# Summing the row offsets of a chunk with 14 identity products of 98 columns in place of 7 of 196

## Chip, cores and metric

The kernel runs on one core of one Trainium2 chip. The metric is the time of one launch in device microseconds; shown are the median of three runs and one execution taken by the hardware profiler.

## What is computed

A graph layer is followed by a feed-forward layer with top-1 routing over 8 experts, for 12,500 nodes of 256 features and 200,000 edges sorted by `src`:

```python
support = layernorm(x) @ W
msgs = support[dst] * edge_weight[:, None]
x = x + segment_sum(msgs, src, 12500)
# then: x = x + top-1 expert FFN(layernorm(x)), 8 experts, capacity 1.25*T/E
```

The change lies in the first stage, where the kernel sorts the edges into buckets, one bucket for each block of 128 source nodes (98 blocks).

## The kernel before

**Stages.** The program is written by hand for each engine, with semaphores. It has five stages: a preparation; the *sort* (functions named `sort_chunks` on TensorE and VectorE, `support` on ScalarE); the *messages* (gather and scale rows, scatter them into DRAM); the *sums* of the buckets; routing and the experts. The sort also computes the product of the normed `x` with `W`, one block of 128 nodes at a time, since that work is independent of the edges.

**Chunks.** The edges are cut into 112 chunks of 14 x 128. `ohb[:, i, t, :]` is the one-hot row (98 wide, fp16) of edge (partition, t) of chunk `i`: it has a one in the column of the edge's bucket. The ring holds 16 chunks; 16 chunks are a sweep, 8 chunks a *half sweep*, and there are 14 half sweeps. Below, a chunk is called by its place `k` (0 to 7) in its half sweep. For each chunk:

- VectorE writes the one-hots (L858, two chunks at a time in k = 0 to 3), for the half sweep after this one.
- TensorE counts them per bucket with 14 matmuls of 98 columns (`prefix`, L1548; two chunks' worth in each of k = 0 to 3), ScalarE takes the result (`upto`, L1330).
- `starts` (L1579, L1580) puts the bucket's first free row for each partition into PSUM, and ScalarE takes it to SBUF (`start_h`, L1365).
- VectorE multiplies the one-hots by these starts (L945), writes `ridge` (L950), and later reads the sums of the chunk before (`zread`, L919).
- TensorE makes 4 small products from `ridge` (L1631), and then **the sum of offsets** (L1639): the product `ohb` is zero but in one of 98 columns, and its sum over the 98 columns is wanted for each of the 14 edges of a partition. The matmuls multiply by the identity `ident_h`, so that they only add: 7 slices of `ohb`, each 14 x 14 (edge, columns), are accumulated in one PSUM bank, and `zread` adds the 14 columns that are left.

**What sets the order.** Each engine runs its instructions in the order in which they are written. On TensorE a chunk is: `starts` of the next chunk, `x_times_w` (L1596), `prefix`, `x_transpose` (L1588), `prefix`, then L1631, which waits for `ridge`, then L1639, which waits for the product (semaphore `b_prod`) and for the read of the chunk two back. `x_times_w` waits for ScalarE to have taken the product before it (`sout` L1355, `swhole` L1356). On VectorE a chunk is: one-hots (k below 4), product L945, `ridge` L950, `zread` of the chunk before, and in k = 4 to 7 the statistics of the next 7 blocks of `x` (L967, L971, L973) and the bookkeeping of bucket sizes (`count_rows` L880 to L885 in k = 5, `place_buckets` L891 to L899 in k = 6, `take_step` L903 and `norm_scale` L815, L817 in k = 7). `place_buckets` needs a product of TensorE (L1561) and `take_step` another (L1566). In the last half sweep there are no one-hots, statistics or bookkeeping left.

After the last chunk VectorE makes tables from `zsel` (L982 to L999), and its first step of the messages (L1023) also waits for the last store of `support` to DRAM.

Of the kernel before, what the change touches and what calls it, by code (L numbers as in the profile page):

```python
# [5 lines left out]
def bass_gnn_then_top1_ffn(  # L6
# [22 lines left out]
    ALU = mybir.AluOpType  # L29
    ACT = mybir.ActivationFunctionType  # L30
    AX = mybir.AxisListType
# [15 lines left out]
    GB = 7  # L47
# [5 lines left out]
    CT = 14  # L53
# [57 lines left out]
    with ctx:  # L111
# [3 lines left out]
        def sem(name):  # L115
            return ctx.enter_context(nc.semaphore(name))
# [54 lines left out]
        def sb_in(stack, name, shape, dt=f32):  # L171
            return stack.enter_context(nc.sbuf_tensor(name, shape, dt))
# [39 lines left out]
        ohb = sb_in(front, "ohb", [P, SWEEP, CT, BLOCKS], f16)  # L212
        start_h = sb_in(front, "start_h", [P, 2, BLOCKS], f16)
        upto = sb_in(front, "upto", [P, SWEEP, BLOCKS], f16)
        ident_h = sb_in(front, "ident_h", [P, P], f16)
# [65 lines left out]
        ps = ctx.enter_context(nc.psum_tensor("ps", [P, 8, 512], f32))  # L281
# [38 lines left out]
        b_zread = sem("b_zread")  # L320
# [89 lines left out]
        def since(eng, semaphore, count):  # L410

            if isinstance(count, int) and count <= 0:
                return
            eng.wait_ge(semaphore, count)
# [378 lines left out]
        def _(dve):  # L793
# [123 lines left out]
            def zread(c, r):  # L917
                dve.wait_ge(b_red, c + 1)
                nc.vector.tensor_reduce(zsel[:, bass.ds(c * CT, CT)],  # L919
                                        ps[:, 2 + r, 0:CT * CT].rearrange("p (t b) -> p t b", t=CT), AX.X, ALU.add).then_inc(b_zread, 1)  # L920

            def place_rows(at):
                dve.wait_ge(b_row, at * HALF + HALF)
# [3 lines left out]
            def sort_chunks(it):  # L927
                head = isinstance(it, int) and it == 0
                last = isinstance(it, int) and it == SWEEPS - 1
                for i in range(SWEEP):  # L930
# [20 lines left out]
                    if not (head and i == 0):  # L951
                        zread(c - 1, (i + 1) % 2)
# [21 lines left out]
                    if k == 7:  # L974
                        take_step(it * 2 + h + 1)
                        norm_scale(g, o)
            turns(dve, SWEEPS, sort_chunks)
            zread(CH - 1, (CH - 1) % 2)
            place_rows(CH // HALF - 1)

# [547 lines left out]
        def _(pe):  # L1528

            pe.wait_ge(s_const, 31)  # L1530
            for c in range(TC):
# [5 lines left out]
                for n, table in enumerate((srcR, dstR, wR)):  # L1537
                    done = nc.tensor.transpose(ps[:, 1 + c % 2, n * P:(n + 1) * P], table[:, c, :], ident[:, :])
# [4 lines left out]
            def prefix(c, r):  # L1543
                pe.wait_ge(a_oh, c + 1)

                since(pe, a_upto, c)
                for t in range(CT):
                    done = nc.tensor.matmul(ps[:, 0, 0:BLOCKS], from_h[:, :], ohb[:, r, t, :], start=t == 0, stop=t == CT - 1)  # L1548
                done.then_inc(a_v, 1)

            def totals(at, h):
                pe.wait_ge(a_upto, at * HALF + HALF)

                since(pe, m_ready, at)
                for k in range(HALF):
                    done = nc.tensor.matmul(ps[0:BLOCKS, 7, k:k + 1], upto[:, h * HALF + k, :], last_h[:, :], start=True, stop=True)
                done.then_inc(a_tot, 1)

            def offsets(at):
                pe.wait_ge(m_n4, at + 1)  # L1560
                nc.tensor.matmul(ps[:, 7, HALF:2 * HALF], before[:, :], n4[:, bass.ds(at * HALF, HALF)], start=True, stop=True)\  # L1561
                    .then_inc(m_excl, 1)

            def steps(at):
                pe.wait_ge(m_gap, at + 1)
                nc.tensor.matmul(ps[:, 7, 2 * HALF:3 * HALF], diff[:, :], gap[:, bass.ds(at * HALF, HALF)], start=True, stop=True)\  # L1566
                    .then_inc(m_step, 1)
# [8 lines left out]
            def starts(c, r):  # L1576

                since(pe, b_start, c)
                nc.tensor.matmul(ps[:, 1, 0:BLOCKS], ident_h[:, :], upto[:, r, :], start=True, stop=False)  # L1579
                nc.tensor.matmul(ps[:, 1, 0:BLOCKS], n4_h[:, bass.ds(c, 1)].to_broadcast([P, P]), four_h[:, 0:BLOCKS],  # L1580
                                 start=False, stop=True).then_inc(b_z, 1)

            def x_transpose(n, j):
                pe.wait_ge(s_xn, n + 1)

                since(pe, s_xts, n)
                for k in range(KD):
                    done = nc.tensor.transpose(ps[:, 5, k * P:(k + 1) * P], xin[:, j, k * P:(k + 1) * P], ident[:, :])  # L1588
                done.then_inc(s_xt, 1)

            def x_times_w(n, r):
                pe.wait_ge(s_xts, n + 1)

                since(pe, s_high, n)
                for k in range(KD):
                    done = nc.tensor.matmul(ps[:, 6, 0:D], xTs[:, r * KD + k, :], Ws[:, k, :], start=k == 0, stop=k == KD - 1)  # L1596
                done.then_inc(s_sp, 1)
# [3 lines left out]
            def sort_chunks(it):  # L1601
                head = isinstance(it, int) and it == 0
                last = isinstance(it, int) and it == SWEEPS - 1
                for i in range(SWEEP):
                    c = it * SWEEP + i
                    h, k = i // HALF, i % HALF
                    if not (last and i == SWEEP - 1):
                        starts(c + 1, (i + 1) % SWEEP)
                    ahead = not (last and h == 1)
                    j = h * GB + k  # L1610
                    if not (head and i == 0) and k <= GB - 1:
                        x_times_w(it * BU + j - 1, (j + 1) % 2)
                    if ahead and k < HALF // 2:
                        prefix(it * SWEEP + (h + 1) * HALF + 2 * k, (1 - h) * HALF + 2 * k)
                    if k < GB:
                        x_transpose(it * BU + j, j)
                    if ahead and k < HALF // 2:
                        prefix(it * SWEEP + (h + 1) * HALF + 2 * k + 1, (1 - h) * HALF + 2 * k + 1)
                    if ahead and k == HALF // 2:
                        totals(it * 2 + h + 1, 1 - h)  # L1620
                    if ahead and k == 6:
                        offsets(it * 2 + h + 1)
                    if ahead and k == 7:
                        steps(it * 2 + h + 1)

                    if k == 0:
                        since(pe, b_place, it * 2 + h)
                        pe.wait_ge(m_ready, it * 2 + h + 1)
                    pe.wait_ge(b_ridge, c + 1)
                    for r in range(PL):  # L1630
                        done = nc.tensor.matmul(ps[:, 4, k * PL + r:k * PL + r + 1],  # L1631
                                                ridge[:, i % 2, :].rearrange("p (m r) -> p r m", r=PL)[:, r, :],
                                                step_h[:, bass.ds(c, 1)], start=True, stop=True)
                    done.then_inc(b_row, 1)

                    pe.wait_ge(b_prod, c + 1)
                    since(pe, b_zread, c - 1)
                    for b in range(GB):
                        done = nc.tensor.matmul(ps[:, 2 + i % 2, 0:CT * CT].rearrange("p (t b) -> p t b", t=CT), ident_h[:, :],  # L1639
                                                ohb[:, i, :, b * CT:(b + 1) * CT], start=b == 0, stop=b == GB - 1)  # L1640
                    done.then_inc(b_red, 1)
            turns(pe, SWEEPS, sort_chunks)
            x_times_w(BLOCKS - 1, (BLOCKS - 1) % 2)

# [210 lines left out]
```

## Time and profile before

| what | value |
|---|---|
| median of 3 runs | 2864.91 us (2864.14 to 2866.78) |
| the profiled execution, its own time | 2864.28 us |
| its span on the core | 2862.1 us |
| TensorE busy, whole span | 2591.4 us (91%) |
| VectorE busy, whole span | 2229.3 us (78%) |
| ScalarE busy, whole span | 1078.2 us (38%) |

Engine names: PE is TensorE's matmuls, PEld its weight loads, DVE VectorE, ACT ScalarE, POOL GpSimd. PEclk is the granted TensorE clock, 1.0 being 2.4 GHz and 0.5 being 1.2 GHz. Times in rows are microseconds from the start of the span.

### The profile page before, as it was taken

Reading aid. Unit: us, or ns where it says so; the run is one execution under the profiler, and the core shown is the slowest. Engines: PE = TensorE matmul, PEld = TensorE weight load, DVE = VectorE, ACT = ScalarE, POOL = GpSimd, SP = SyncE. Lnnn points to the kernel's source line nnn. Section 1 sums busy time; section 2 is a strip of 40 time slices with the busy share of each in tenths; the row PEclk is TensorE's granted clock in tenths of the full one; section 3 lists DMA queues with packets and bytes.
Section 4 is the critical chain, followed back from the end, with each engine's and each line's share of the span. In section 5 each row is a group of like instructions: output and inputs, shape, how many; then the busy total and the mean of one; then the engine's idle time right before and its main releaser. Section 6 shows DMA issues by size and latency. Waiting matters only on the chain.

```text
span 2862.1 us, 61675 instructions
## 1 busy us (share of the span) xinstructions
PE 2591.4 (91%) x18983; PEld 2305.8 (81%) x18984; DVE 2229.3 (78%) x6085; ACT 1078.2 (38%) x2261; POOL 1394.2 (49%) x1365
## 2 busy tenths in 40 slices
PE   2888887999999999799999999999996999999996
PEld 2677776888888888688888888888895878878885
DVE  7888887888888888588888988888554677766675
ACT  0454554666666666300000000000263544554453
POOL 1122223666666666655555555555276243332333
PEclk7899998999999999899999999999855999999998
DMA  4478786999999999998888887888743131220221
GB/s 123 173 267 306 269 319 256 355 359 356 359 357 356 354 362 356 344 373 293 266 267 265 268 264 263 269 262 268 243 165 109 44 113 47 75 79 27 79 76 40
DMA packets 277508, 674.24 MB, mean 236 GB/s; under 512 B 44619, under 2 KB 112860, under 8 KB 277327
## 3 DMA queue, kind: packets, MB, share of 16 engines
q0 software_dynamic: 145920, 469.77, 46.3%
q1 hardware_dynamic: 131407, 202.33, 20.6%
q8 instruction: 80, 1.31, 0.2%
q14 instruction: 101, 0.83, 0.1%
HBM read 351.44 MB, written 376.23 MB: 254 GB/s over the span
## 4 chain that ended last, share of the span: by engine, by line
PE 75%; ACT 9%; DVE 8%; issue 4%; DMA 2%; DVEq 1%; POOL 1%; SPq 0%; ACTq 0%; POOLq 0%
PE ps L1712 30%; PE ps L1680 14%; PE ps L1816 8%; PE ps L1803 6%; ACT msg L1418 5%; PE ps L1669 4%; PE ps L1596 3%; PE ps L1548 3%; PE ps L1765 2%; PE ps L1658 2%; PE ps L1749 1%; ACT h L1500 1%; DMA fin_rows<-buf 1%; ACT hT L1506 1%; PE ps L1639 1%
## 5 line engine op out<-in xcount | busy, mean ns | idle before, releaser
L1712 PE MATMUL ps<-msg 128*128 128x256 f32 x3920 | 848.6, 380 | 15.8 <-DVE msg L1103 15.8
L1712 PEld LDWEIGHTS ps<-msg 128*128 128x128 f32 x3920 | 746.3, 190 | 117.9 <-DVE msg L1103 16.0
L710 POOL DMA_INDIRECT msg<-bounce,take_ring x490 | 489.6, 999 | 356.9 <-issue 353.7
L692 POOL DMA_INDIRECT bounce<-msg,put x448 | 483.9, 1080 | 243.7 <-issue 124.4
L1680 PE MATMUL ps<-win,oht 128*128 128x256 f32 x3584 | 543.5, 294 | 48.5 <-ACT msg L1418 48.5
L1418 ACT ACTIVATE msg<-ps 128x512 f32<-128x512 f32 x896 | 487.4, 596 | 239.2 <-PE ps L1680 239.2
L1103 DVE TENSOR_SCALAR msg<-iota,codes,msg 128x128 f32<-128x128 f32 x1960 | 551.2, 355 | 18.0
L1680 PEld LDWEIGHTS ps<-win,oht 128*128 128x128 f32 x3584 | 458.3, 190 | 94.1 <-ACT msg L1418 85.8
L1066 DVE TENSOR_SCALAR oht<-ps,iota_p 128x512 fp32r<-128x512 f32 x448 | 305.4, 744 | 118.5 <-PE ps L1669 117.5
L1324 ACT ACTIVATE sd<-ve 128x7 f32<-128x7 f32 x28 | 6.0, 214 | 883.0 <-DVE ve L811 883.0
L1816 PE MATMUL ps<-w2p,hT 128*128 128x256 f32 x2304 | 297.3, 288 | 14.1 <-DVE hT L1277 13.9
L1816 PEld LDWEIGHTS ps<-w2p,hT 128*128 128x128 f32 x2304 | 285.3, 195 | 23.4 <-DVE hT L1277 21.3
L1803 PE MATMUL ps<-fxT,w1p 128*128 128x512 f32 x1152 | 272.9, 397 | 15.1 <-issue 11.4
L784 POOL DMA_INDIRECT out_dram<-res,fidx x128 | 141.3, 1104 | 293.4 <-DVE res L1301 234.0
L1803 PEld LDWEIGHTS ps<-fxT,w1p 128*128 128x128 f32 x1152 | 219.3, 192 | 61.9 <-issue 12.1
L673 POOL TENSOR_TENSOR sout<-swhole,sout 128x256 fp32r<-128x256 f32 x98 | 84.7, 865 | 359.9 <-ACT swhole L1356 359.9
L1500 ACT ACTIVATE h<-ps,b1s 128x512 f32<-128x512 f32 x192 | 133.0, 692 | 265.2 <-PE ps L1803 210.4
L1277 DVE TENSOR_TENSOR hT<-h,hT 128x512 fp32r<-128x512 f32 x192 | 128.2, 692 | 115.0 <-ACT hT L1506 112.4
L1099 DVE TENSOR_SCALAR codes<-msg,used 128x4 f32<-128x4 f32 x490 | 121.9, 249 | 63.5 <-DMA msg<-bounce,take_ring 38.8
L1506 ACT ACTIVATE hT<-ps,b1s 128x512 fp32r<-128x512 f32 x192 | 132.9, 692 | 0.0
L759 POOL DMA_INDIRECT buf<-xr,slots x98 | 96.0, 980 | 70.6 <-DVE slots L1222 45.6
L1548 PEld LDWEIGHTS ps<-ohb,from_h 128*128 128x128 f16 x1568 | 84.2, 102 | 55.0 <-issue 25.6
(225 smaller groups left out, 3215.8 us busy)
## 6 DMA issues: line engine op xcount, KB each, us to landing
bounce<-zero SPq DMA_DIRECT2D x13, 3612.0 KB, 15.2
win<-support_dram SPq DMA_DIRECT2D x112, 256.0 KB, 6.0
support_dram<-sout SPq DMA_DIRECT2D x14, 1792.0 KB, 13.7
buf<-zero SPq DMA_DIRECT2D x13, 1280.0 KB, 18.0
fin_rows<-buf SPq DMA_DIRECT2D x32, 520.0 KB, 3.7
xin<-in_x_dram SPq DMA_DIRECT2D x13, 896.0 KB, 6.1
xr<-in_x_dram SPq DMA_DIRECT2D x13, 896.0 KB, 19.3
out_dram<-xr SPq DMA_DIRECT2D x13, 896.0 KB
```

Of the source, the lines that this page charges most:

```text
L692: pool.indirect_dma_start(out=bounce, out_offset=bass.IndirectOffsetOnAxis(ap=put[:, k, r:r + 1], axis=0), in_=msg[:, k * PL + r, :], in_o ...
L710: pool.indirect_dma_start(out=msg[:, slot, :], out_offset=None, in_=bounce, in_offset=bass.IndirectOffsetOnAxis(ap=take_ring[:, i // GB, i ...
L1066: nc.vector.tensor_scalar(oht[:, k % 2, q * K4:(q + 1) * K4, :].rearrange("p c m -> p (c m)"), ps[:, 1 + q, :], iota_p[:, 0:1], None, ALU. ...
L1103: done = nc.vector.tensor_scalar(oh2(slot)[:, k, :], iota_1[:, :], codes[:, i % 2, j, k:k + 1], msg[:, slot, K4 * D + K4 + k:K4 * D + K4 + ...
L1418: nc.scalar.activation(msg[:, k * PL + pair // 2, pair % 2 * 2 * D:(pair % 2 + 1) * 2 * D], ps[:, 5 + pair % 2, :], ACT.Copy).then_inc(g_m ...
L1500: nc.scalar.activation(h32[:, f % 4, :], ps[:, HB[f % 4], :], ACT.Relu, bias=b1s[:, bass.ds(e, 1), f])
L1506: nc.scalar.activation(hT[:, 0, f, :], ps[:, HB[f % 4], :], ACT.Relu, bias=b1s[:, bass.ds(e, 1), f]).then_inc(f_hs, 1)
L1548: done = nc.tensor.matmul(ps[:, 0, 0:BLOCKS], from_h[:, :], ohb[:, r, t, :], start=t == 0, stop=t == CT - 1)
L1680: done = nc.tensor.matmul(ps[:, 5 + pair % 2, i * D:(i + 1) * D], oht[:, k % 2, pair * 2 + i, :], win[:, k, part * D:(part + 1) * D], star ...
L1712: done = nc.tensor.matmul(ps[:, i % 2, 0:D], oh2(slot)[:, k, :], msg[:, slot, k * D:(k + 1) * D], start=j == 0 and k == 0, stop=j == BPL - ...
L1803: last = nc.tensor.matmul(ps[:, HB[f % 4], :], w1p[e][:, a, k, f * P:(f + 1) * P], fxT[:, b, k, :], start=k == 0 and a + b == 0, stop=k == ...
L1816: last = nc.tensor.matmul(ps[:, 5 + i // 2, i % 2 * D:(i % 2 + 1) * D], hT[:, a, f, i * P:(i + 1) * P], w2p[e][:, b, f, :], start=f == 0 a ...
```

## The change

The 98 columns are cut the other way: 14 slices of 14 x 7 in place of 7 slices of 14 x 14. PSUM then holds 7 partial sums for each edge in place of 14, and VectorE's read adds 98 numbers per partition in place of 196. `CT` is 14, `GB` is 7.

```diff
@@ VectorE, zread
                 nc.vector.tensor_reduce(zsel[:, bass.ds(c * CT, CT)],
-                                        ps[:, 2 + r, 0:CT * CT].rearrange("p (t b) -> p t b", t=CT), AX.X, ALU.add).then_inc(b_zread, 1)
+                                        ps[:, 2 + r, 0:CT * GB].rearrange("p (t b) -> p t b", t=CT), AX.X, ALU.add).then_inc(b_zread, 1)
@@ TensorE, sort_chunks
-                    for b in range(GB):
-                        done = nc.tensor.matmul(ps[:, 2 + i % 2, 0:CT * CT].rearrange("p (t b) -> p t b", t=CT), ident_h[:, :],
-                                                ohb[:, i, :, b * CT:(b + 1) * CT], start=b == 0, stop=b == GB - 1)
+                    for b in range(CT):
+                        done = nc.tensor.matmul(ps[:, 2 + i % 2, 0:CT * GB].rearrange("p (t b) -> p t b", t=CT), ident_h[:, :],
+                                                ohb[:, i, :, b * GB:(b + 1) * GB], start=b == 0, stop=b == CT - 1)
```

Nothing else differs: no instruction changes its place on any engine, and every wait stays as it was.

## Rows read from the trace of the kernel before

**Rows 1.** The page's part 1: busy us, share, instructions of the span.
```profile
PE 2591.4 (91%) x18983; PEld 2305.8 (81%) x18984; DVE 2229.3 (78%) x6085; ACT 1078.2 (38%) x2261; POOL 1394.2 (49%) x1365
```

**Rows 2.** Busy time by stretch, the sort stage: start:end, length, engines, clock, DMA.
```profile
82.70:455.00 372.30, 323.11 (x3627) 277.43 (x3624) 319.67 (x794) 186.17 (x629) 84.59 (x98) 0.97 0.74 274
```

**Rows 3.** Timeline of TensorE, chunk k = 1: start, us, what, count, [idle before].
```profile
250.83 0.79 PE L1548 MATMUL ps<-ohb,from_h 128*128 128x98 f16 x14 [0.20 <-ACT upto L1330]
251.47 0.27 PE L1631 MATMUL ps<-step_h,ridge 128*128 x4
251.59 0.79 PE L1639 MATMUL ps<-ohb,ident_h 128*128 128x196 f16 x7
252.23 0.20 PE L1579 MATMUL ps<-upto,ident_h 128*128 128x98 f16 x1
252.64 0.45 PE L1596 MATMUL ps<-Ws,xTs 128*128 128x256 f32 x1 [0.17 <-ACT swhole L1356]
```

**Rows 4.** Timeline of VectorE, chunks k = 4 to 7 of one half sweep.
```profile
233.84 0.36 DVE L919 TENSOR_REDUCE zsel<-ps 128x196 f32 x1 [0.46 <-PE ps L1639]
234.12 1.40 DVE L967 BATCH_NORM_STATS2 stats<-xin 128x6 f32<-128x256 f32 x4
...
236.49 0.36 DVE L919 TENSOR_REDUCE zsel<-ps 128x196 f32 x1
...
240.84 0.35 DVE L919 TENSOR_REDUCE zsel<-ps 128x196 f32 x1
...
243.12 0.34 DVE L950 TENSOR_SCALAR ridge<-iota_r,excl 128x512 f16<-128x512 f16 x1
243.38 0.35 DVE L919 TENSOR_REDUCE zsel<-ps 128x196 f32 x1
```

**Rows 5.** Timeline of TensorE, the same chunks.
```profile
236.64 1.10 PE L1596 MATMUL ps<-Ws,xTs 128*128 128x256 f32 x4 [0.20 <-ACT swhole L1356]
239.19 1.10 PE L1596 MATMUL ps<-Ws,xTs 128*128 128x256 f32 x4 [0.38 <-ACT swhole L1356]
241.06 0.27 PE L1631 MATMUL ps<-step_h,ridge 128*128 x4 [0.43 <-DVE ridge L950]
242.54 0.36 PE L1566 MATMUL ps<-gap,diff 128*128 x2 [0.47 <-DVE gap L899]
243.59 0.27 PE L1631 MATMUL ps<-step_h,ridge 128*128 x4 [0.69 <-DVE ridge L950]
```

**Rows 6.** The chain that ended last, from k = 7 into the next half sweep.
```profile
243.59 0.27 PE ps L1631 x4
243.85 0.66 PE ps L1639 x7
...
247.97 0.65 PE ps L1639 x7
```

**Rows 7.** Single lines: durations min/median/max in ns, first and last start, forms.
```profile
L919 DVE TENSOR_REDUCE zsel<-ps x112: 345/355/364, 84.1 to 452.7; 128x196 f32 x80, 128x14 f32<-128x196 f32 x32
L1048 DVE TENSOR_REDUCE msg<-ps x112: 196/200/205, 467.5 to 1169.2; 128x16 f32<-128x48 f32 x112
L1639 PEld LDWEIGHTS ps<-ohb,ident_h x784: 95/97/152, 82.7 to 452.3; 128*128 128x128 f16 x196
L1631 PEld LDWEIGHTS ps<-step_h,ridge x448: 110/115/151, 82.5 to 451.8; 128*128 128x128 f16 x150
```

**Rows 8.** Timeline: last half sweep on TensorE, then VectorE's first step of the messages.
```profile
447.27 1.10 PE L1596 MATMUL ps<-Ws,xTs 128*128 128x256 f32 x4 [0.38 <-ACT swhole L1356]
462.78 0.36 DVE L1023 COPY pairs<-val 128x196 bf16<-128x196 bf16 x1 [1.23 <-DMA support_dram<-sout]
```

**Rows 9.** L1639 alone by half sweep: start:end, length, PE, PEld, clock, DMA.
```profile
109.30:137.10 27.80, 6.56 (x57) 4.75 (x58) 0.94 0.81 303
...
192.10:221.00 28.90, 6.81 (x56) 4.86 (x57) 0.88 0.80 300
221.00:247.80 26.80, 6.34 (x56) 4.64 (x57) 1.00 0.68 254
247.80:274.30 26.50, 6.36 (x57) 4.68 (x58) 1.00 0.80 292
...
409.80:435.80 26.00, 6.66 (x56) 4.80 (x56) 0.94 0.94 368
```

**Rows 10.** Timeline of TensorE, k = 7 to k = 0 where the clock fell.
```profile
214.88 1.30 PE L1639 MATMUL ps<-ohb,ident_h 128*128 128x196 f16 x7
216.15 2.04 PE L1596 MATMUL ps<-Ws,xTs 128*128 128x256 f32 x4
```

## The prediction

> **What bounds the kernel now.** I read four views, in this order. The page's first part says that TensorE is busy for 91% of the span and VectorE for 78% [rows 1], which says nothing yet about the sort stage, where both changed lines lie. The busy time by stretch [rows 2] shows that stage from its first sum of offsets to its last: 372.3 us, TensorE busy for 323 and VectorE for 320, both at about 86%. So neither bounds all of it, and the question is which of them is late in which chunk. The timelines of one half sweep answer that. In k = 1 TensorE streams without a gap from the count (L1548) over L1631 and L1639 to L1579, and then sits idle for 0.17 us until ScalarE has taken the product before (L1596 waits for `swhole`) [rows 3]: the loop there runs over TensorE and ScalarE, and L1639 lies in front of a wait that hides 0.17 us of it. From the read at 233.84, which waited 0.46 us for TensorE, VectorE works through k = 4 to 7 with hardly a gap until its `ridge` of k = 7 at 243.12 [rows 4], and in that time it is TensorE that waits, 0.43, 0.47 and 0.69 us at a time, for VectorE's results [rows 5]. At 243.59 the chain goes back to TensorE: L1631 waited for `ridge`, and behind it come L1639 of k = 7 and, in the next half sweep, L1639 of k = 0 [rows 6]. So in each half sweep but the last the path is: L1639 of k = 3, VectorE's work of some 9.6 us, L1631 and L1639 of k = 7, TensorE through k = 0, the TensorE and ScalarE loop of k = 1 to 3. The last half sweep has no such VectorE stretch, and L1596 there waits 0.38 us for ScalarE after each L1639 [rows 8].
>
> **What VectorE saves.** Each of the 112 reads (L919) takes 355 ns for 196 numbers, and another read of the same kind, from PSUM with 48 numbers, takes 200 ns [rows 7]. That is 155 ns for 148 numbers, 1.05 ns each; 98 numbers less make 103 ns less, so the read should take 252 ns. What counts are the reads inside the VectorE stretch: at 233.84, 236.49 and 240.84 [rows 4]. The fourth, at 243.38, stands behind the `ridge` that TensorE waits for; it only brings forward the one-hots of the next k = 0, which TensorE may or may not wait for. The reads of k = 1 to 3 lie where VectorE is ahead. So 3 reads x 0.103 us = 0.31 us for each half sweep, with 0.41 as the other end if the fourth counts. There are 13 half sweeps with such a stretch: **-4.0 us**, at the other end -5.4. I take three, since behind the fourth the chain shows TensorE. The waits of TensorE in the stretch (0.43 and 0.69 us) shrink by the same amounts and are not used up, so nothing else takes the place of VectorE there.
>
> **What TensorE pays.** The columns stay the same, 14 x 98 = 7 x 196 = 1372, and 784 matmuls with as many weight loads are added. The program already holds the nearest thing: the count (L1548) is 14 matmuls of 98 fp16 columns with a weight load each. It lasts 0.79 us like the 7 of 196, and from its start to the start of the next kind of matmul go 0.64 us (250.83 to 251.47); for L1639 it is also 0.64 us (251.59 to 252.23) [rows 3]. So twice the instructions for the same columns cost **0** within the 0.01 us of the rows. One thing the count does not share: its 98 columns lie side by side, while the new slices read 14 runs of 7 fp16 numbers, where the old read 14 runs of 14. The nearest row for reading in pieces is the weight load of L1631, whose elements are 4 apart: 115 ns against 97 for the contiguous one of the same 128 columns [rows 7], 18 ns for 128 columns, 14 ns for 98. At that price a block of 14 is longer by 0.19 us. Three blocks of a half sweep lie on the path (k = 3, 7 and 0), those of k = 1 and 2 hide 0.17 us of it, and those of k = 4 to 6 lie beside VectorE: 3 x 0.19 + 2 x 0.02 = 0.61 us, less the 0.31 saved, times 13, makes +3.9 us. That is the upper end. The lower end is a cost of 0: no column goes away, so nothing can be gained. I take 0, since half the columns per run is nearer to the old slices, whose runs of 14 already keep pace with the contiguous count.
>
> The Trainium skill prices this edit against the change. "TensorE: Matmul & The Clock Gate", in its section on the back-to-back issue gap, adds 2.5 ns to each matmul of a stream beside its columns. By that 7 more matmuls make a block 17 ns longer, 0.7 us over the 39 blocks on the path, and the sum would be 0.7 us higher. The two 0.64 us above do not show it, but they would hardly show so little.
>
> **The sum.** The profiled execution took 2864.28 us, 0.6 under the median of 2864.91. 2864.28 - 4.0 = 2860.3 on its own scale; on that of the median, **2860.9 us**. What is gained in the sort is kept: the first step of the messages waits for the last store of the stage [rows 8], and that store follows the last product of `x`, which moves forward with everything else; VectorE had 1.23 us to spare there, so the last reads bring nothing of their own. Later stages have no changed instruction.
>
> **The clock.** In six of the thirteen half sweeps after the first chunks the granted clock fell for a while to 1.2 GHz, mostly between k = 7 and k = 0, behind the stretch in which TensorE waited most: lengths of 27.8 and 28.9 us with a mean clock of 0.94 and 0.88, against 26.8 and 26.5 at 1.00 [rows 9]. L1639 took 1.30 us there in place of 0.79, and the four L1596 2.04 in place of 1.10 [rows 10, 5]. So a fall costs about 1.2 us (27.8 less 26.6), the double one 2.3, and the one in 409.8 to 435.8 nothing. Falls in other places after the change, or one or two more or fewer, move the time by 1.2 to 2.4 us either way. I put none in the sum, and two in the range.
>
> **Rivals.**
> *A, slower: short runs read slowly.* If TensorE fetches runs of 7 fp16 numbers (14 bytes, every other one starting on an odd multiple of 2 bytes) at half speed, a matmul of 98 takes the 91 ns that one of 196 takes now (0.64 / 7) and a block grows by 0.63 us. On the path that is 3 x 0.63 for k = 3, 7 and 0, and 2 x 0.46 for k = 1 and 2 beyond the 0.17 that the wait hides; less 0.31: +2.5 us for each half sweep, +32.5 for 13, and 7 x (0.63 - 0.38) = +1.8 in the last: 2899 us. It turns the sign at 0.10 us per block (three blocks against 0.31 us), that is where the new matmuls follow each other at over 53 ns in place of 46 (0.64 / 14), and passes 0.2% at about 62 ns. Against it speak the runs of 14 in L1639 [rows 3], and the weight loads with elements 4 apart, which lost 18 ns in 128 columns [rows 7].
> A rule of the Trainium skill stands behind it: "Advanced Engine Details and Errata", under memory cachelines, says that SBUF is read in lines of 16 bytes and that a line wants at least two hits to hide its access. A run of 14 bytes often lies over two lines, and may leave one element alone in one of them. No row here has such runs.
> *B, no change: the gain is hidden.* In k = 4 and 5 the TensorE and ScalarE loop takes 2.55 us for a chunk (L1596 at 236.64 and 239.19, each waiting for `swhole` [rows 5]), nearly as long as VectorE. If that loop is the later one, VectorE's 0.31 us are lost in its waits: 2864.9. Against it, the three waits for VectorE in k = 6 and 7.
> *C, faster: fewer falls of the clock.* TensorE waits less in k = 6 and 7, which is where it idles before a fall. Two to four falls less are 2.4 to 4.8 us more gain: 2856.1 to 2858.5. For it speaks that the falls come in that one place; against, that 0.31 us of some 2 us of idleness is little.
> *D, no change: more falls.* The half sweep is shorter, its quiet stretch comes round more often, and one to three more falls take 1.2 to 3.6 us back: 2862.1 to 2864.5.
>
> **How the numbers follow.** A run of this kernel can tell about 0.2%, 5.7 us, from no change. My forecast has 0.50, A 0.08, B 0.10, C 0.22 and D 0.10. Faster by over 0.2% means under 2859.2: C, and 0.08 of the forecast's own share (its end with the fourth read is 2859.5, and a fall less takes it below): 0.30. Slower by over 0.2%, above 2870.6: A, 0.08. The rest, 0.62, is within 0.2%. The range goes from 2857.0 (four reads, 2859.5, and two falls less) to 2868.8 (the sum with runs at the price of elements 4 apart, 0.61 x 13 = 7.9 us above it, which takes in B, D and two falls more); it leaves out A and the lower part of C, under 0.2 together.
>
> **What the profile after should show.** L1639: 1568 matmuls of 128x98, 14 in about 0.79 us, with the next matmul 0.64 us behind the first. L919: 250 ns. Half sweeps without a fall of 26.2 to 26.5 us in place of 26.5 to 26.8, and L1631 of k = 6 and 7 waiting some 0.2 and 0.3 us less for `ridge`. It is wrong if the 14 take over 0.85 us, if the reads stay above 300 ns, if the half sweeps at full clock are as long as before (B), or if the number of falls has changed by more than two.

## The result and the profile after

| | median us | lowest to highest | runs |
|---|---|---|---|
| before | 2865.34 | 2864.14 to 2868.25 | 7 |
| changed | 2872.21 | 2870.34 to 2877.14 | 7 |

The ratio is 1.0028 (95% interval 1.0019 to 1.0037): the changed kernel is slower by about 7 us, outside the range of the prediction. The profiled execution took 2872.21 us, its span is 2870.1 us, 8.0 us longer than before.

First, the two changed lines in the kernel after (single lines: durations min/median/max in ns, first and last start in us, forms):

```profile
L1639 PEld LDWEIGHTS ps<-ohb,ident_h x1568: 94/97/139, 83.0 to 452.2; 128*128 128x128 f16 x196
L1639 PE MATMUL ps<-ohb,ident_h x1568: 214/218/277, 83.0 to 452.2; 128*128 128x98 f16 x196
L919 DVE TENSOR_REDUCE zsel<-ps x112: 244/258/261, 84.4 to 452.5; 128x98 f32 x80, 128x14 f32<-128x98 f32 x32
```

The read takes 258 ns in place of 355 [rows 7], near the 252 of the estimate. More telling are the first and last starts: L1639 runs from 83.0 to 452.2 us. Before, its weight loads ran from 82.7 to 452.3 [rows 7]. The stage in which everything changed is as long as it was, and ends at the same time.

The timeline of TensorE in a chunk k = 1 after the change, to be read against [rows 3]:

```profile
276.02 0.79 PE L1548 MATMUL ps<-ohb,from_h 128*128 128x98 f16 x14 [0.20 <-ACT upto L1330]
276.64 0.27 PE L1631 MATMUL ps<-step_h,ridge 128*128 x4
276.77 0.94 PE L1639 MATMUL ps<-ohb,ident_h 128*128 128x98 f16 x14
277.55 0.21 PE L1579 MATMUL ps<-upto,ident_h 128*128 128x98 f16 x1
277.60 0.21 PE L1580 MATMUL ps<-four_h,n_h 128*128 128x98 f16 x1
277.82 1.10 PE L1596 MATMUL ps<-Ws,xTs 128*128 128x256 f32 x4
```

From the start of L1639 to L1579 go 0.78 us in place of 0.64. From L1639 to L1596 it is 1.05 us both before (251.59 to 252.64) and after: the idle 0.17 us in front of L1596 has been used up, as its missing mark shows.

Where the 8 us are, the experts' first line tells. The rows of L1803 in the kernel before and, below, in the one after:

```profile
L1803 PE MATMUL ps<-fxT,w1p x1152: 387/389/796, 2216.7 to 2828.1; 128*128 128x512 f32 x192
```

```profile
L1803 PE MATMUL ps<-fxT,w1p x1152: 387/389/796, 2216.5 to 2836.1; 128*128 128x512 f32 x192
```

Up to the first matmul of the experts the changed kernel is 0.2 us ahead (2216.5 against 2216.7); at the last one it is 8.0 us behind. All of the loss lies in a stage whose code is the same in both. The waits of that stage name it: in total, times, longest. Before:

```profile
PE ps L1803 <- issue: 11.4, 4, 5.0
```

After:

```profile
PE ps L1803 <- issue: 20.5, 4, 7.8
```

In both kernels TensorE sat idle four times in front of L1803 with no other engine to blame; after the change for 9.1 us more. The timeline shows one of the four after the change; in the kernel before the same matmul started at 2348.89 after 3.46 us:

```profile
2351.07 2.50 PE L1803 MATMUL ps<-fxT,w1p 128*128 128x512 f32 x5 [6.49 <-issue]
```

What TensorE's sequencer did there is in the row of L1825, the `If` that skips a quad of an expert which has no tokens. Before:

```profile
L1825 PEldq COMPARE_BRANCH  x40: 65/169/1663, 2240.3 to 2840.5; - x40
```

After:

```profile
L1825 PEldq COMPARE_BRANCH  x40: 65/169/3693, 2240.0 to 2850.4; - x40
```

The median branch takes 0.169 us in both, the longest 1.66 us before and 3.69 after; over 1 us are three of them before and seven after. The trace also holds transfers of instructions; in the stretch around that matmul after the change (DMA queue, kind: packets, MB, share):

```profile
q8 instruction: 3, 0.05, 1.7%
```

Three packets of 0.05 MB together, so 16 KB each. They were moved between 2340 and 2352 us, the first two at 2343.7 and 2346.8, inside the two longest branches of that stretch (3.3 and 2.9 us from 2342.7 and 2346.6). In the kernel before, the transfer that goes with each of the three branches over 1 us had begun 1.1 to 1.4 us ahead of the branch; after the change it began only in the wait, in four of the seven branches 0.9 to 1.4 us into it and in three 0.1 to 0.2. How many instructions a transfer holds can be estimated where the code runs straight: six transfers from 2376.5 to 2498.3 us go with 1371 recorded matmuls and weight loads of TensorE, 229 for each, and some 17 other recorded instructions come to each. That is near 256, the number of 64 bytes in 16 KB.

### The profile page after: what moved, and what is told of

It reads as the page before. It is cut to its first block, busy times and chain, and to the rows that moved or that the text cites. A ratio compares the mean times of both kernels' runs of the same rounds, so it can differ in the third digit from the quotient of the medians.

```text
span 2870.1 us, 63243 instructions
## 1 busy us (share of the span) xinstructions
PE 2605.2 (91%) x19767; PEld 2322.2 (81%) x19768; DVE 2213.5 (77%) x6085; ACT 1077.4 (38%) x2261; POOL 1386.7 (48%) x1365
## 4 chain that ended last, share of the span: by engine, by line
PE 76%; DVE 8%; ACT 7%; issue 4%; DMA 2%; DVEq 1%; POOL 1%; SPq 0%; ACTq 0%; POOLq 0%
PE ps L1712 30%; PE ps L1680 14%; PE ps L1816 8%; PE ps L1803 6%; ACT msg L1418 5%; PE ps L1669 4%; PE ps L1596 3%; PE ps L1548 2%; PE ps L1765 2%; PE ps L1639 2%; PE ps L1658 2%; PE ps L1749 1%; DMA fin_rows<-buf 1%; ACT hT L1506 1%; ACT h L1500 1%
## 5 line engine op out<-in xcount | busy, mean ns | idle before, releaser
L1803 PE MATMUL ps<-fxT,w1p 128*128 128x512 f32 x1152 | 275.4, 399 | 24.1 <-issue 20.5
L1803 PEld LDWEIGHTS ps<-fxT,w1p 128*128 128x128 f32 x1152 | 221.1, 194 | 71.6 <-issue 21.2
L673 POOL TENSOR_TENSOR sout<-swhole,sout 128x256 fp32r<-128x256 f32 x98 | 77.0, 786 | 367.5 <-ACT swhole L1356 367.5
```

The lines of the kernel that those rows point to most:

```text
L1803: last = nc.tensor.matmul(ps[:, HB[f % 4], :], w1p[e][:, a, k, f * P:(f + 1) * P], fxT[:, b, k, :], start=k == 0 and a + b == 0, stop=k == ...
```

## Experiments

**Theory F.** The change adds 672 instructions to TensorE's stream: 7 pairs of weight load and matmul for each of 16 chunks, in three copies of the sweep (first, loop, last). The experts' code lies 672 instructions further on, and 672 is 2 x 256 + 160. Its position relative to the blocks of 16 KB has changed, and a skipped quad, whose body (144 matmuls with their weight loads) is longer than a block, now jumps to code that is not there yet and whose transfer has not begun. **Rival S.** The loss comes from the work of the sort stage or the clock in it. Of the first four runs two decide between these; the other two look at the two halves of the change alone.

The padding used in them is never executed; it stands in TensorE's branch for edges that don't fit the fast path, in front of the routing and the experts. Shown is the first kernel's; the others have 48, 80, 112, 144, 16 or 112 in place of 336, each a pair of weight load and matmul:

```diff
                     nc.tensor.matmul(ps[:, 4, 0:D], ueq[:, 1, :], urows[:, D:2 * D].bitcast(f32), start=False, stop=True).then_inc(u_m, 1)
                 pe.nop()
+                for _ in range(336):
+                    nc.tensor.matmul(ps[:, 7, 0:8], ident_h[:, :], ident_h[:, 0:8], start=True, stop=True)
```

### The kernel before, with the code behind moved by 672 instructions

> The kernel before, with 336 pairs of weight load and matmul added to TensorE's stream where they are never executed (the branch for edges that don't fit): 672 instructions, as many as the change adds ahead of that place. Theory F (the position of the experts' code in the instruction stream): the skips of unfilled quads at L1825 become as slow as after the change (3 to 3.7 us each in place of 0.3 to 1.7), the idle before L1803 put down to issue goes from 11.4 to about 20 us, and the time from 2865 to about 2873. Rival S (the sort stage or the clock in it): no work has changed, so 2865 and the same stalls as before.

Measured: 2872.45 us (9 runs), ratio 1.003 (1.002 to 1.004). The waits of the experts' stage and the branch in this kernel (two lines lower here):

```profile
PE ps L1805 <- issue: 19.5, 4, 7.6
```

```profile
L1827 PEldq COMPARE_BRANCH  x40: 65/169/3612, 2244.4 to 2858.0; - x40
```

Not one executed instruction differs from the kernel before, and the time is that of the changed kernel. Theory F holds, S falls.

### The changed kernel, with its code moved on to a multiple of 256

> The changed kernel, with 48 never executed pairs (96 instructions) at the same place, so that the code behind lies 768 = 3 x 256 instructions later than in the kernel before. Theory F, if what matters is the position within a block of 16 KB (256 instructions of 64 bytes, the size of the instruction transfers in the trace): the stalls are those of before, and the time is 2865 less what the sort stage gains, 0 to 1 us: 2864 to 2865. If the position counts over a longer stretch than one block, 2868 to 2873. Rival S: 2872 as after the change.

Measured: 2865.0 us (11 runs), ratio 1.0001 (0.9992 to 1.0010).

```profile
PE ps L1805 <- issue: 11.3, 4, 5.3
```

```profile
L1827 PEldq COMPARE_BRANCH  x40: 65/169/1500, 2238.0 to 2839.8; - x40
```

Adding 96 instructions that never run gives the 7 us back: moved by 768 in all, the code is as fast as in its old place. That fits blocks of 256, and the 16 KB of a transfer speak for them; no two kernels here lie 256 apart, so a longer period that divides 768 is not excluded by the times alone. And this is the run that shows what the edit itself is worth, with its side effect taken out: nothing that can be measured, the interval reaching from 2.3 us faster to 2.9 slower. The 4 us that the prediction saw in it are outside that, and the next runs look for them.

### Fourteen products with long runs

The code behind lies as in the run before this one (96 never executed instructions, left out below).

```diff
-                    for b in range(GB):
-                        done = nc.tensor.matmul(ps[:, 2 + i % 2, 0:CT * CT].rearrange("p (t b) -> p t b", t=CT), ident_h[:, :],
-                                                ohb[:, i, :, b * CT:(b + 1) * CT], start=b == 0, stop=b == GB - 1)
+                    for u in range(2):
+                        for b in range(GB):
+                            done = nc.tensor.matmul(ps[:, 2 + i % 2, u * GB * CT:(u + 1) * GB * CT].rearrange("p (t b) -> p t b", t=GB), ident_h[:, :],
+                                                    ohb[:, i, u * GB:(u + 1) * GB, b * CT:(b + 1) * CT], start=b == 0, stop=b == GB - 1)
```

> 14 products of 98 columns per chunk, but each of 7 edges x 14 columns, so that the runs read are of 14 fp16 numbers as before the change; the read is of 196 numbers as before; 96 never executed instructions as in the run beside it. Theory R (short runs slow TensorE): the matmuls of L1639 follow each other at 45 to 47 ns, as the count's 98 contiguous columns do (46), and not at 55. Rival I (a fixed cost per matmul and weight load of this place): 55 ns as in the changed kernel. Time: 2865 by R, 2866 to 2867 by I.

Measured: 2866.04 us (10 runs), ratio 1.0002 (0.9993 to 1.0011). Its chunk on TensorE:

```profile
279.17 0.27 PE L1631 MATMUL ps<-step_h,ridge 128*128 x4
279.30 0.80 PE L1640 MATMUL ps<-ohb,ident_h 128*128 128x98 f16 x14
279.94 0.21 PE L1579 MATMUL ps<-upto,ident_h 128*128 128x98 f16 x1
```

From L1640 to L1579 go 0.64 us, as with 7 products of 196, and the starts of its matmuls lie 45 ns apart (median in the trace) against 55 ns in the changed kernel. Over all chunks at full clock the median is 0.639 us against 0.631 for the 7 products and 0.770 in the changed kernel. So twice the instructions for the same columns cost 8 ns, near nothing, as the prediction said, and what makes the changed block 0.14 us longer are the runs of 7. Theory R holds.

### The short read alone

```diff
-                                        ps[:, 2 + r, 0:CT * CT].rearrange("p (t b) -> p t b", t=CT), AX.X, ALU.add).then_inc(b_zread, 1)
+                                        ps[:, 2 + r, 0:CT * GB].rearrange("p (t b) -> p t b", t=CT), AX.X, ALU.add).then_inc(b_zread, 1)
```

> TensorE as before the change (7 products of 196), VectorE reads only half of the sums (98 of 196 numbers); the kernel leaves out the other half, so its offsets are incomplete. This is the saving of VectorE alone, with the code behind in its old place. If the prediction's step on VectorE holds (three reads of 0.1 us per half sweep on the path), the half sweeps at full clock are 0.3 us shorter than before and the sort stage 4 us: 2861. If the loop over TensorE and ScalarE hides it: 2865.

Measured: 2865.36 us (10 runs), ratio 0.9998 (0.9989 to 1.0008). Without any cost on TensorE and with the code in its old place the shorter read brings nothing that the total time can show. The interval excludes the 4.0 us of the forecast (that would be 0.9986), but not a gain of 2 to 3. Where the reads are lost, the timeline in k = 5 shows:

```profile
259.30 0.79 PE L1639 MATMUL ps<-ohb,ident_h 128*128 128x196 f16 x7
260.23 0.26 DVE L919 TENSOR_REDUCE zsel<-ps 128x98 f32 x1
260.32 0.73 POOL L673 TENSOR_TENSOR sout<-swhole,sout 128x256 fp32r<-128x256 f32 x1 [1.99 <-ACT swhole L1356]
260.49 0.59 DVE L880 TENSOR_SCALAR n_i<-tot  x1
261.11 0.17 DVE L882 TENSOR_SCALAR n_i<-n_i  x1
```

The same stretch of the kernel before:

```profile
262.16 0.79 PE L1639 MATMUL ps<-ohb,ident_h 128*128 128x196 f16 x7
263.10 0.36 DVE L919 TENSOR_REDUCE zsel<-ps 128x196 f32 x1
263.18 0.73 POOL L673 TENSOR_TENSOR sout<-swhole,sout 128x256 fp32r<-128x256 f32 x1 [1.99 <-ACT swhole L1356]
263.38 0.56 DVE L880 TENSOR_SCALAR n_i<-tot  x1
263.97 0.17 DVE L882 TENSOR_SCALAR n_i<-n_i  x1
```

The read is 0.10 us shorter, yet L882 starts 1.81 us after L1639 in both. Two things pin it. The read does not start when VectorE is free but 0.14 to 0.15 us after the end of L1639 of k = 4 (259.30 + 0.79, read at 260.23; before, 262.16 + 0.79 and 263.10). And L880, an instruction on 8 numbers, takes 0.56 to 0.59 us and ends 0.03 us after GpSimd's L673 (263.91 and 263.94; 261.05 and 261.08). L673 follows ScalarE's `swhole`, so its end is set by the loop over TensorE and ScalarE, whatever VectorE does.

What the reads bring further on must be compared between half sweeps in the same condition. In the kernel before, the first half sweep of a turn of the loop takes 3.77 us from its first L1639 to the second if it follows a half sweep at full clock, and 3.96 if the clock fell in the one ahead of it. The kernel with 224 never executed instructions (below), which runs the same work as the kernel before, has half sweeps behind a fall, as the half read and the changed kernel have. These are starts of L1639 in the first half sweep of a turn, itself at full clock and behind a fall, counted from that of k = 0:

| kernel | k = 1 | k = 3 | k = 5 | k = 6 | k = 7 | next k = 0 |
|---|---|---|---|---|---|---|
| before, 224 added, from 300.84 | 3.96 | 11.88 | 16.90 | 20.33 | 23.02 | 26.65 |
| half read alone, from 190.49 | 3.96 | 11.88 | 16.90 | 20.35 | 22.70 | 26.34 |
| changed, from 246.34 | 3.97 | 11.88 | 16.91 | 20.32 | 22.70 | 26.47 |

Up to k = 6 the three are the same, so the reads before it are hidden, as is the longer block of the changed kernel. Then the half read gains 0.34 us in one step, with one read of 0.10 us in it. Its rows in k = 6, first with the whole read:

```profile
321.17 0.79 PE L1639 MATMUL ps<-ohb,ident_h 128*128 128x196 f16 x7
321.45 0.78 DVE L895 SCALAR_TENSOR_TENSOR gap<-cumc,brow,n  x1
321.48 0.73 POOL L673 TENSOR_TENSOR sout<-swhole,sout 128x256 fp32r<-128x256 f32 x1 [1.81 <-ACT swhole L1356]
322.33 0.17 DVE L899 TENSOR_TENSOR gap<-gap,excl  x1
323.86 0.79 PE L1639 MATMUL ps<-ohb,ident_h 128*128 128x196 f16 x7
```

With half of it:

```profile
210.84 0.79 PE L1639 MATMUL ps<-ohb,ident_h 128*128 128x196 f16 x7
211.01 0.23 DVE L895 SCALAR_TENSOR_TENSOR gap<-cumc,brow,n  x1
211.13 0.72 POOL L673 TENSOR_TENSOR sout<-swhole,sout 128x256 fp32r<-128x256 f32 x1 [1.82 <-ACT swhole L1356]
211.34 0.54 DVE L899 TENSOR_TENSOR gap<-gap,excl  x1
213.19 0.79 PE L1639 MATMUL ps<-ohb,ident_h 128*128 128x196 f16 x7
```

With the whole read L895 meets GpSimd's subtraction and takes 0.78 us, and L899 comes after it. With the half read L895 starts 0.12 us ahead of the subtraction and takes 0.23; only L899 is held, until the subtraction ends. The 0.10 us of one read so became 0.34. It is the same in the first half sweep of each of the loop's last four turns, whatever the clock did before it: L895 takes 0.77 to 0.79 us in the kernel before and 0.23 with the half read and in the changed kernel. In the first half sweep of the loop (26.67 against 26.66 us) nothing is gained.

### Other positions of the code

> The changed kernel with 160 never executed instructions: the code behind lies 832 instructions later than before the change, 64 past a multiple of 256. Theory F (position within a block of 256 instructions): the time moves with the stalls at L1825 and in front of L1803 and with nothing else: the idle put down to issue before L1803 lies between 3 and 22 us, and the time differs from 2865 by the difference of that idle from 12 us, within 2 us. Which of the two extremes this position is near to, the theory does not say. Rival S (clock and sort only): 2865 like the run with 96.

> The same with 224 never executed instructions, 128 past a multiple of 256, near to the changed kernel's own position (160 past). Theory F: slow like the changed kernel, 2870 to 2874, idle before L1803 about 20 us. Rival S: 2865.

> The same with 288 never executed instructions, 192 past a multiple of 256. Theory F: the time follows the idle before L1803 (2865 plus that idle less 12 us, within 2 us). If some position has less idle than the kernel before had, this or the one at 64 shows it: 2858 to 2863. Rival S: 2865.

> The kernel before with 32 never executed instructions of TensorE at the same place: 32 past a multiple of 256. Positions 0, 64, 128, 160 and 192 gave 11, 18, 21, 20 and 16 us of idle before L1803. If the idle rises evenly from 0 to 64, it is 14 to 15 us here and the time about 2868. If the best position lies between, the idle is under 10 us and the time 2860 to 2863: a version faster than both. Rival S: 2865.

> The same with 224 never executed instructions, 224 past a multiple of 256, between the positions 192 (16 us of idle) and 0 (11 us). Evenly between them: 13 to 14 us of idle, 2867. If the best position lies here: under 10 us and 2860 to 2863. Rival S: 2865.

Measured, with the idle of TensorE before its first expert line put down to issue, from one profiled execution each:

| instructions added ahead, past a multiple of 256 | kernel | idle, us | longest skip, us | median us (runs) | ratio, 95% interval |
|---|---|---|---|---|---|
| 0 | before | 11.4 | 1.66 | 2865.34 (7) | |
| 0 | changed, 96 added | 11.3 | 1.50 | 2865.0 (11) | 1.0001 (0.9992 to 1.0010) |
| 32 | before, 32 added | 13.5 | 1.63 | 2867.86 (10) | 1.0012 (1.0003 to 1.0022) |
| 64 | changed, 160 added | 17.6 | 3.85 | 2869.72 (10) | 1.0018 (1.0008 to 1.0027) |
| 128 | changed, 224 added | 20.8 | 3.95 | 2875.63 (5) | 1.0036 (1.0021 to 1.0050) |
| 160 | changed | 20.5 | 3.69 | 2872.21 (7) | 1.0028 (1.0019 to 1.0037) |
| 160 | before, 672 added | 19.5 | 3.61 | 2872.45 (9) | 1.003 (1.002 to 1.004) |
| 192 | changed, 288 added | 16.4 | 3.77 | 2870.31 (10) | 1.0018 (1.0009 to 1.0028) |
| 224 | before, 224 added | 11.6 | 2.30 | 2864.28 (10) | 1.0001 (0.9992 to 1.0011) |

The median less 2865 follows the idle less 12 us: 2.9 and 1.5, 4.7 and 5.6, 10.6 and 8.8, 7.2 and 8.5, 7.5 and 7.5, 5.3 and 4.4, -0.7 and -0.4, all within 2 us. At 0 and at 160 a kernel with and one without the change stand side by side; the position tells, the change does not. The first column counts as if 256 were the period; by the distances themselves the kernels are moved by 0, 32, 224, 672, 768, 832, 896 and 960 instructions. The forecast of 13 to 14 us of idle at 224 was too high. No position tried is better than that of the kernel before, which had been lucky: of the seven, five cost 3 to 11 us. No version that beats both came out of it.

### GpSimd out of VectorE's way

L673 splits off the low part of the support. In three more kernels it handles 8 of 256 columns; the rest of the low part is set to zero once:

```diff
+            s_low = sem("s_low")
+            pool.memset(sout[:, :, D + 8:2 * D].bitcast(f32), 0.0).then_inc(s_low, 1)
+            pool.wait_ge(s_low, 1)
...
-                        pool.tensor_tensor(out=sout[:, at, D:2 * D], in0=swhole[:, at % 2, :], in1=sout[:, at, 0:D].bitcast(f32),
+                        pool.tensor_tensor(out=sout[:, at, D:D + 8], in0=swhole[:, at % 2, 0:8], in1=sout[:, at, 0:8].bitcast(f32),
```

> The kernel before, with GpSimd's subtraction in the sort (L673, 0.73 us for each block of x) cut to 8 of its 256 columns; it leaves out the low part of the support for the other 248. The base for the two runs beside it. L880, whose 8 columns took 0.56 us, should take about 0.17 us if it was held up by GpSimd (theory G), 0.56 if not (theory N). Half sweeps at full clock by G: 0.1 to 0.5 us shorter than 26.8 and 26.7.

> The changed kernel with the 96 never executed instructions and GpSimd's subtraction cut in the same way. Theory G (GpSimd's work held up VectorE's next instruction, so that a shorter read changed nothing): half sweeps at full clock now 0.1 to 0.2 us shorter than those of the run beside it, with TensorE's longer block of L1639 taking the rest. Theory L (the loop over TensorE and ScalarE is what bounds k = 4 and 5 in any case): no more than the 0.1 us that the change gives with GpSimd's work in place.

> 7 products of 196, VectorE reads half of the sums (the offsets are incomplete), and GpSimd's subtraction cut as beside it: the saving of VectorE alone, without GpSimd in its way. Theory G: half sweeps at full clock 0.2 to 0.3 us shorter than in the run with GpSimd's work cut and the whole read, in odd ones too, where the half read alone had given 0.09. Theory L: 0.1 us shorter, as with GpSimd's work in place.

Measured, one execution each: 2848.0 us for the first, 2846.6 for the second, 2840.3 for the third; the kernel before, run once beside them, took 2869.6. The bookkeeping instruction (L884 in these) in the kernel before with GpSimd's work cut, against 172/558/564 ns for the same line L880 of the kernel before:

```profile
L884 DVE TENSOR_SCALAR n_i<-tot x14: 159/161/171, 76.3 to 410.0; - x10, 128x8 int32<-128x8 f32 x4
```

So its 0.56 us were GpSimd's doing. The lengths of half sweeps are taken from the starts of L1639 of k = 0. These are the three of the first kernel, whose differences are 25.53 and 26.01 us:

```profile
238.70 0.79 PE L1643 MATMUL ps<-ohb,ident_h 128*128 128x196 f16 x7
264.23 0.79 PE L1643 MATMUL ps<-ohb,ident_h 128*128 128x196 f16 x7
290.24 0.79 PE L1643 MATMUL ps<-ohb,ident_h 128*128 128x196 f16 x7
```

Half sweeps in the loop in which the clock did not fall differ by their place in it (first or second of a turn), so both are given (means of one to four half sweeps each; the loop's first turn and its last half sweep differ by up to 0.5 us and are left out). With GpSimd's work whole the first ones also differ by what came before; the 26.46 follows a half sweep at full clock, and no other in its column does. With 8 columns all the first ones follow full clock.

| kernel | GpSimd's work | first, us | second, us | a pair, us |
|---|---|---|---|---|
| before | whole | 26.46 | 26.79 | 53.25 |
| before (first: with 224 added) | whole | 26.65 | 26.79 | 53.44 |
| half read alone | whole | 26.34 | 26.70 | 53.04 |
| changed | whole | 26.48 | 26.67 | 53.15 |
| before | 8 columns | 25.53 | 26.01 | 51.54 |
| half read alone | 8 columns | 25.38 | 25.79 | 51.17 |
| changed, 96 added | 8 columns | 25.72 | 25.92 | 51.64 |

GpSimd's work itself costs more than expected: without it the half sweeps are 0.93 and 0.78 us shorter (26.46 and 26.79 against 25.53 and 26.01), where 0.1 to 0.5 had been written down. The short read alone brings 0.31 and 0.09 us with GpSimd's work in place (26.34 and 26.70 against 26.65 and 26.79), 0.40 for a pair, and 0.15 and 0.22 with it cut, 0.37 for a pair, where three reads of 0.097 us in each would be 0.58. So theory G is right that GpSimd holds up single instructions of VectorE, L880 above all, but not that this is why the read gained little: with GpSimd out of the way it gains no more. Theory L, that the loop over TensorE and ScalarE bounds k = 4 and 5 in any case and the read gains the same either way, fits: with the subtraction cut k = 5 too starts 16.7 us after k = 0 with either read. Its 0.1 us for each half sweep was too low. The changed kernel, which should have been 0.1 to 0.2 us shorter by G, is 0.05 longer than the one beside it (0.10 for a pair): once GpSimd is out of the way, the longer block of L1639 costs all that the read gives. With GpSimd's work in place it keeps 0.29 of the 0.40 of a pair. With the total times of these three one can't compare them, since the clock fell two times in the sort of the first, once in the second and never in the third.

## Why the prediction was wrong, point by point

- **"Later stages have no changed instruction."** This is the step that failed, and it cost the sign. It looked at what the instructions do and not at where they lie; that no instruction changes its place holds for the order on each engine, not for the position in the stream. The unchanged experts' code moved by 672 instructions, and TensorE stood idle for 9.1 us more in front of L1803. With the code moved by the same 672 instructions and nothing else changed, the kernel before took 2872.45 us. The prediction's list of what would show it wrong had no line on this stage. The Trainium skill, "Runtime: NRT & Kernel Launch", names the mechanism in its section on the mechanics of instruction fetch: code is refilled in blocks of 16 KiB, and a taken branch to a block outside what has been fetched waits for the transfer. The trace agrees: the packets are of 16 KB, and the return at 768 instructions is three times the 256 estimated above.
- **"What VectorE saves": -4.0 us.** The size of a read was right, 258 ns for 252 forecast. The count of reads on the path was not: a pair of half sweeps gains 0.40 us in place of 2 x 0.31, and the first in the loop nothing. The waits of TensorE for `ridge` in k = 6 and 7 were read as proof that all of VectorE's work before them was on the path. But up to k = 6 the chunks start at the same times with either read, which is the mechanism of rival B. Two instructions in that stretch ended when another engine let them: the read in k = 5 started on L1639, and L880 ended with GpSimd. What is gained in k = 6 depends on whether L895 comes ahead of GpSimd's subtraction. VectorE was busy without a gap and still not what set the time in k = 4 and 5; L880 with 0.56 us for 8 numbers, beside L882 with 0.17 for the same 8, was there to be seen.
 "GPSIMD Engine Reference" in the Trainium skill, in its table of specifications, has GpSimd and VectorE share their SBUF interfaces, with contention for VectorE's instructions in a 2-port perf mode or with two inputs from SBUF. The trace agrees for L895, which reads `cumc` and `n`: 0.78 us beside L673 and 0.23 ahead of it. L880 reads one tile and took 558 ns beside L673 and 161 with 8 columns of it; whether it runs in such a mode no run here shows.
- **"What TensorE pays": 0.** Wrong in size. The number of instructions was free, as taken from the count (0.64 us both, and 0.639 against 0.631 in the 14 products with long runs). The runs were not: 55 ns between starts in place of 46, a block 0.14 us longer. The upper bound from elements 4 apart, 0.19 us, did hold, and rival A's turning point was "over 53 ns". So A's mechanism was real, at 9 ns for each matmul and not the 45 it took. Nor were there three blocks on the path of each half sweep: with GpSimd's work in place the changed kernel is behind the half read by 0.14 us in the first half sweep of a turn, where only the block of k = 7 tells, and not at all in the second. The cacheline rule of the Trainium skill's "Advanced Engine Details and Errata" speaks in its direction; that lines with a single hit are the reason was not tried. Of the 17 ns per block that the prediction worked out from the section on the issue gap, the 14 products with long runs show 8 (0.639 against 0.631 us). That section gives its 2.5 ns for a matmul by itself; for back-to-back ones the same page has it under "Wait — 56ns, not 53.3ns?".
- **The waits that cover.** The 0.17 us in front of L1596 hid the longer blocks of k = 1 and 2, as said; the blocks of k = 0 and 3 were hidden too, since the chunks up to k = 6 start at the same times.
- **The clock.** The number of falls from the first to the last chunk was six before, seven after, and six or seven in the first four experiments. It moves single executions and is not what divides the two kernels.
- **The sum of the edit alone.** Like for like, a pair of half sweeps at full clock is 0.29 us shorter (53.15 against 53.44); those of the loop's first turn are 0.15 longer and 0.07 shorter, and its last one 0.12 longer. An estimate for the ten half sweeps of the loop is 0.8 us, and the kernel in the same code position is at 1.0001. That is rival B's result, no change, by a mixture of its mechanism (another engine's loop hides part of VectorE's gain) and a small part of A's. That B's number comes out is in part luck, since it had no place for A's.

## What to carry to other kernels

A change that adds or removes instructions moves all code behind it in that engine's stream. Where that code jumps over bodies of hundreds of instructions, compare the idle put down to issue and the longest branch in stages that the edit does not touch, and pad a never executed place before judging the edit: here the padding was worth 7 us and the edit nothing that could be measured. A busy engine is on the path only as far as each of its instructions starts when the one before ends and lasts as long as its size says; one that lasts three times as long as its neighbour of the same size is waiting for someone.

## What the runs showed of the hardware beyond that

- GpSimd's 98 subtractions of 256 columns (0.73 us each) lengthen a pair of half sweeps by 1.7 us: with 8 columns it is 51.54 against 53.25, by estimate about 11 us over the thirteen, and the clock of TensorE fell two times in the sort in place of six. The whole kernel took 2848.0 us, one execution, against 2869.6 for one of the kernel before beside it and a median of 2865. How much of this goes through VectorE's held instructions and how much through GpSimd's own time was not taken apart.
- Two instructions of VectorE can be held or not by 0.1 us of difference in their start: L895 took 0.78 us when it started 0.03 us ahead of a subtraction of GpSimd, and 0.23 when it started 0.12 ahead.
- A matmul whose moving operand is read in runs of 14 fp16 numbers keeps pace with a contiguous one (45 and 46 ns for 98 columns); in runs of 7 it takes 55. Why is open.
- The idle for code varies with the position by 9 us, mostly over four places (11.3 to 20.8 us), and a single branch took up to 4.5 us (the one back to the head of the experts' loop, in the changed kernel with 224 added).
